# Unread TensorE products in three pauses of a two-layer transformer kernel

### What is the reference?

```python
x = L0_attn_x                                   # (8, 512, 128), f32
xn = _layernorm(x)
x = x + _L0_attn_ref(xn, ...) + _L0_ffn_ref(xn, ...)
xn = _layernorm(x)
x = x + _L1_attn_ref(xn, ...) + _L1_ffn_ref(xn, ...)

# L0: causal softmax attention; experts weighed by how often each is chosen
scores = einsum('bthd,bshd->bhts', q, k * softmax_scale) + causal_mask
out = einsum('bhts,bshd->bthd', softmax(scores), v) @ Wout + bout

# L1: full attention with a penalty from a gate g = sigmoid(x @ Wg + bg)
penalties = res(g_i, g_j) * clip((s - 2) ** (1 - g) + 2 - abs(i - j), 1e-32, 1)
probs = softmax(q k' / sqrt(HEAD_DIM) + log(max(penalties, 1e-32)))
ctx = probs @ v
# L1 network: a shared expert, and the best 2 of 8 routed experts for each token
```

### Which lines change?

`keep_busy` issues n matrix products of a 128x128 f16 identity with 128x512 f16 columns that lie in SBUF (the mask in layer 0, part of the split stream in layer 1). They write a PSUM bank that a later product starts afresh, nothing reads what they write, and they carry no semaphore. 28 stand in layer 0 behind the value product of sequence 0; 24 in layer 1 at the same place, ahead of the gate row; 9 in layer 1 behind the first score tile, ahead of the first penalty transpose.

```diff
 CHUNKS = ((0, 2), (2, 8))
+BUSY = (28, 24, 9)
 LOADS_EARLY, LOADS = 5, 20
...
+                def keep_busy(bank, n):
+
+                    full = mask_q[:, :, :].rearrange("p k q -> p (k q)") if l == 0 else xsplit[:, 0, (B - 1) * S:B * S]
+                    for _ in range(n):
+                        mm(bank, ident16[:, :], full, start=True, stop=True)
+
                 pe.wait_ge(consts, 3)
                 turn_tiles(l, 0)
                 turn_tiles(l, 1)
...
                     gate_logits(l, b)
                 values(0)
+                keep_busy(banks[0], BUSY[l])
                 if l == 1:
                     gates_row(0)
                     pe.wait_ge(ze_ok, 1)
 
                 def turn_ahead(p):
 
+                    if l == 1 and p == 1:
+                        keep_busy(banks[2], BUSY[2])
                     if l == 1 and p % 2 == 1:
                         turn_penalty(0, p // 2)
                     b = p + (2 if l == 1 else 5)
```

### What did one profiled run look like?

One profiled execution on the slowest core, in us unless ns is written; L12 is line 12 of the kernel. 1 busy time (PEld: TensorE's weight loads), 2 busy tenths in 40 slices (PEclk: granted clock), 3 DMA queues, 4 the chain that ended last, 5 costly groups with the idle time before them and its releaser, 6 DMA issues.

```text
span 1169.3 us, 22864 instructions
## 1 busy us (share of the span) xinstructions
PE 1019.6 (87%) x8504; PEld 448.0 (38%) x8504; DVE 873.8 (75%) x1315; ACT 766.0 (66%) x1077; POOL 451.0 (39%) x673
## 2 busy tenths in 40 slices
PE   3788888888877896768989999999999999899996
PEld 2523332333232453622222222222222222699865
DVE  4667766777776598698878888888888761588877
ACT  1146655666665312656868888888888767799985
POOL 2023333334333880130444644242424232177750
PEclk9569998999998898559989999999999999999998
DMA  6302092112200440310120403030303102333335
GB/s 171 117 2 71 23 86 85 54 53 85 85 22 26 127 144 29 98 36 2 37 64 20 118 20 109 15 105 19 101 22 98 28 28 82 112 92 95 92 104 155
DMA packets 98365, 82.88 MB, mean 71 GB/s; under 512 B 22385, under 2 KB 90737, under 8 KB 98257
## 3 DMA queue, kind: packets, MB, share of 16 engines
q1 hardware_dynamic: 78288, 70.92, 21.1%
q0 software_dynamic: 4544, 9.38, 2.4%
q10 hardware_dynamic: 15424, 1.11, 1.6%
HBM read 38.24 MB, written 34.49 MB: 62 GB/s over the span
## 4 chain that ended last, share of the span: by engine, by line
PE 68%; DVE 22%; ACT 3%; issue 3%; ACTq 1%; DMA 1%; SPq 1%; DVEq 0%; POOL 0%
PE av L1644 16%; DVE mx L1176 13%; PE ring L1610 10%; PE ring L1562 8%; PE ring L1598 6%; PE ring L1810 4%; PE misc L1506 4%; PE ring L1752 3%; PE ring L1825 3%; PE misc L1489 2%; DVE parts L1122 1%; PE ring L1786 1%; PE av L1427 1%; PE ring L1571 1%; PE misc L1454 1%
## 5 line engine op out<-in xcount | busy, mean ns | idle before, releaser
L1176 DVE TENSOR_REDUCE mx<-ring 128x2 f32<-128x1024 f32 (+2 forms) x448 | 504.7, 1146 | 130.8 <-PE ring L1562 128.2
L903 ACT ACTIVATE probs<-ring 128x1024 f32<-128x1024 f32 (+1 forms) x448 | 427.8, 963 | 211.2 <-PE ring L1598 111.9
L1644 PE MATMUL av<-probs,wx 128*32 128x512 f32 (+3 forms) x2048 | 237.8, 549 | 3.6 <-ACT av_s L757 1.8
L1598 PE MATMUL ring<-qst,kst 32*128 32x512 f16 (+3 forms) x1024 | 170.9, 353 | 54.3 <-DVE mx L1176 50.7
L532 POOL TENSOR_SCALAR_AFFINE_SELECT probs<-probs 128x256 f32<-128x256 f32 x256 | 101.6, 409 | 261.5 <-ACT probs L903 260.2
L1562 PE MATMUL ring<-kst,qst 32*128 32x128 f16 (+3 forms) x1408 | 172.4, 311 | 7.1 <-DVE mx L1176 6.9
L1610 PE MATMUL ring<-lp,fold 128*64 128x512 f16 x1024 | 162.5, 398 | 0.0
L1562 PEld LDWEIGHTS ring<-kst,qst 32*128 32x128 f16 x1408 | 52.8, 95 | 203.7 <-issue 162.9
L678 POOL DMA_INDIRECT routed_y<-pw,probs x78 | 87.7, 1124 | 46.3 <-DVE pw L1370 23.5
L645 POOL TENSOR_TENSOR big<-big,lp_hi 128x512 f16<-128x512 f32 x32 | 37.8, 1181 | 175.2 <-ACT lp_hi L803 175.1
L1598 PEld LDWEIGHTS ring<-qst,kst 32*128 32x128 f16 x1024 | 43.3, 92 | 112.0 <-DVE mx L1176 97.8
(11 more groups left out here) (226 smaller groups left out, 1479.0 us busy)
## 6 DMA issues: line engine op xcount, KB each, us to landing
qk_parts<-parts SPq DMA_DIRECT2D x48, 256.0 KB, 2.7
qst<-qk_parts SPq DMA_DIRECT2D x64, 128.0 KB, 2.5
kst<-qk_parts SPq DMA_DIRECT2D x64, 128.0 KB, 2.6
probs<-slot_rows SPq DMA_DIRECT2D x39, 130.0 KB, 2.2
slot_rows<-w_rows SPq DMA_DIRECT2D x26, 193.5 KB, 2.7
weight_halves<-lp SPq DMA_DIRECT2D x8, 512.0 KB, 3.0
lp<-lp_hi SPq DMA_DIRECT2D x16, 256.0 KB, 3.8
lp<-big SPq DMA_DIRECT2D x16, 256.0 KB, 4.6
```

Source lines behind the costliest of these rows:

```text
L903: nc.scalar.activation(dst, src, ACT.Exp, scale=1.0 / (QK_SCALE * QK_SCALE)).then_inc(a["exp_ok"], 1)
L1176: vec.tensor_reduce(dst, src, AX.X, ALU.max).then_inc(a["m_ok"], 1)
L1598: return mm(pair[:, h, to], kst[rows[h], i, k], qst[rows[h], i, q], **flags)
L1644: mm(av[32 * j:32 * j + 32, q:q + width], vexp[:, b % 2, kb, HG * g + j, :], t[:, h, at:at + width], start=quad == 0, stop=quad == NI[l] / ...
```

### What were the times without the change?

| | |
|---|---|
| time, median of 3 runs | 1175.9 us (1168.71 to 1177.81) |
| the profiled execution | 1171.04 us, its span 1169.3 us |
| busy share of the span | TensorE 87%, VectorE 75%, ScalarE 66%, GpSimd 39% |
| the chain that ended last | TensorE 68%, VectorE 22%, ScalarE 3% |
| mean granted TensorE clock | 0.923 |
| granted clock, 26 to 28, 28 to 30, 30 to 32 us | 1.00, 0.90, 0.50 |
| granted clock, 64 to 68, 76 to 78, 78 to 80 us | 0.50, 0.66, 1.00 |
| granted clock, 464 to 466, 466 to 468, 468 to 471 us | 1.00, 0.62, 0.50 |
| granted clock, 518 to 522, 522 to 526, 526 to 530 us | 0.50, 0.68, 1.00 |

### What was predicted before the run?

The prediction took TensorE at half clock to bound much of both prologues. About 2.5 us saved in layer 0 and 3 in layer 1 sum to 5.5, from 1175.9 to about 1170 us, range 1159 to 1177.

### What happened to the run time?

The edit saved 0.69% of the run time.

| | before | changed |
|---|---|---|
| median of 20 executions | 1174.22 us | 1169.79 us |
| shortest and longest | 1168.07, 1177.81 | 1156.06, 1177.42 |
| span of the profiled execution | 1169.3 us | 1169.5 us |
| its mean granted clock | 0.923 | 0.936 |

The ratio is 0.9931, 95% interval 0.9904 to 0.9959: some 5 to 11 us shorter. The ratio leaves out the five longest executions of the changed kernel and none of the kernel before, so it leans towards a gain: over all 20 the medians differ by 4.4 us, 0.4%, and the means by 5.7 us, 0.5%.

A forecast was written before the change was run, and what follows sets the result against it.

The forecast's parts named there:

- That the products fit the pauses: Both prologues: at full clock 28 products take 6.4 us of 7.18, 24 take 5.5 of 6.11, 9 take 2.1 of 3.12.
- The warned case: Both prologues: clock already down when products begin, they take twice as long, about 10 us delay, 1186 us; slower by over 1%: 0.05.
- That the clock falls about 4 us behind layer 0's pause: Layer 0's prologue: transposes and gate products hardly hold full clock for long, so it falls some 4 us after the pause.
- layer 0's term: Layer 0's prologue: about 1.0 us saved on eight transposes, 0.8 on each of two gate product batches, about 2.5 us in all.
- That the gain hangs on how long the clock stays up behind the pause: Both prologues: gain depends on how long the clock stays up afterwards; if through both prologues, some 15 us go.
- That layer 1 gives about 3 us: Layer 1's prologue: gate row about 1.0 us, two transpose sets 0.5 each, one gate product batch 0.8, about 3 us.
- That the sum is 5.5 us: Whole kernel: layer 0's 2.5 us and layer 1's 3 us give 5.5 us, from 1175.9 to about 1170 us.

### Why was the prediction right in its time and wrong in where it comes from?

**The main cause.** The kernel got faster by 0.4% in the medians of 20 executions (1169.79 us against 1174.22) and by 0.7% in the ratio (0.9931, 0.9904 to 0.9959), because the 28 products in layer 0's pause keep TensorE at 2.4 GHz into the transposes, gate products and first score tiles behind the pause. With these products alone the kernel took 1167.35 us against 1172.9 (ratio 0.9959, 0.9922 to 0.9995); in its trace layer 0 ran 24 us at half clock instead of 47.8, and the first weighing of values started at 60.78 us instead of 69.35. With 14 products instead of 28, which leave 4.16 us of the pause empty, the clock fell at 36.4 us, the weighing started at 69.44 and the ratio was 1.0022 (0.9992 to 1.0051).

**That the products fit the pauses: right.** The forecast gave the 28, 24 and 9 products 6.4, 5.5 and 2.1 us at full clock, from a row of the same shape. They took 6.21, 5.34 and 2.12, and left 0.84, 0.94 and 1.67 us of idle time. The warned case, products at half clock that push the prologue back, came in no trace.

**That the clock falls about 4 us behind layer 0's pause, since the same work had not raised it before: wrong as a rule.** This is the step that failed. The forecast read from the kernel before that TensorE, busy from 40 to 44 us with transposes and gate products, stood at half clock, and concluded that this work would not hold a full clock for long. But it was a row of a clock already down. With the clock up behind the pause, it stayed up for 10.9 us of the same work in the trace with layer 0's products alone (to 46.2 us), and for 11.0 us in a second trace of the changed kernel (to 46.8). Only in the first trace of the changed kernel did it fall about as forecast, 2.6 us behind the pause (at 39.3). So layer 0's term, 2.5 us in the forecast, was 8.6 and 8.1 us in the first two. In the third it was 0.3 us against the kernel before, and 1.4 against a trace that began as late as this one and had no products in layer 0 (first weighing at 69.06 us against 70.50). By the time of the kernel with that part alone the term is about 4.8 us (0.4% of 1172.9), with an interval of 0.6 to 9.1 that holds the 2.5 too.

**That the gain hangs on how long the clock stays up behind the pause: right.** Three executions began late: their first weight products took 3.75 us, where the other traces have 2.51 to 2.73. With no products in layer 0 the clock fell at 32.3 us and the first weighing started at 70.50; in the changed kernel it fell at 39.3, and the weighing started at 69.06; with layer 0's 28 products and nine more among the transposes it fell at 49.4, and the weighing started at 63.47. Why it fell at 39.3 us in one trace of the changed kernel and at 46.8 in the other is open; the late start may be the reason, but no run separates it. The start itself differs between these two traces of one kernel: the first weight products took 3.75 and 2.60 us. By the Trainium skill, "TensorE: Matmul & The Clock Gate", section "What's actually happening", the watch over TensorE's activity runs freely and is not reset when a kernel starts. The two lengths fit that, though the rows of the granted clock have 1.00 over them in both traces.

**That layer 1 gives about 3 us: too much in the time.** The mechanism is there: the gate row took 1.13 us instead of 2.04, the clock stayed up to 483 us instead of 466.5 (12 us behind the first pause, where the forecast had 9), and from the layer's first transpose to its fourth penalty transpose 2.5 us were gained in the changed kernel and 1.7 with layer 1's products alone. But with them alone the time did not fall measurably (ratio 1.0010, 0.9983 to 1.0037, so at most 2 us gained). A part went back into a wait: the second penalty transpose then waits 3.42 us for VectorE, 1.59 before. Another went as the layer's first weighing came to run at half clock, 1.88 us in the changed kernel and 1.93 with layer 1's products alone instead of 1.06: up to the sixth penalty transpose only 1.0 and 0.1 us were left. From the layer's first transpose to the end of the span the four traces with products in layer 1 take 712.3 to 714.9 us, the four without 713.5 to 715.5.

**That the sum is 5.5 us: right as a number by luck, from offsetting errors.** Layer 0's term was too small in two of three traces, and layer 1's was too large. By the medians of 20 executions 4.4 us were gained, by the ratio 8; on another chip the same kernel had a ratio of 0.9975 (0.9939 to 1.0010). These intervals overlap, and the size is not known better than that.

**What the forecast did not have: the scatter.** The changed kernel's executions lie between 1156.06 and 1177.42 us, those before between 1168.07 and 1177.81. Two sources are seen. One is layer 0's prologue, where the gain was 1.4 us in one trace and some 8 in two. The other is not the change's: between layer 0's first weighing and layer 1's first transpose the same instructions took 380.8, 386.4 and 394.4 us in three traces, at a mean granted clock of 0.94, 0.92 and 0.90, and the last two ran the same program there; five more traces have 385.2 to 388.7. One trace of each kernel could therefore not show a gain of this size: the first pair had spans of 1169.3 and 1169.5 us.

### What carries over to other kernels?

Where a pause takes TensorE's clock down and TensorE bounds the work behind it, unread products can be worth their trouble, but they must reach to the end of the pause: 28 of them gained, and 14, which left 4.16 us of the pause empty, gained nothing. Look for the wait that ends the steps behind the pause; where it is another engine's, as at layer 1's second penalty transpose here, a clock that stays up is returned as idle time. And read the mean granted clock of every execution beside its time before trusting one pair of traces.

### What did the runs show of the hardware?

That the same work can run long at either clock was not expected. In the kernel before, transposes, gate products and the first score tiles filled TensorE from 36 to 52 us (busy 16.00 of 16.00 us) at 1.2 GHz without raising it. With layer 0's products alone the same instructions ran at 2.4 GHz for some 11 us (35.3 to 46.2 us). They did not hold the clock for good: it fell at 46.2 us though TensorE was busy without a gap from 36.9 to 46.3 us, and in the first trace of the changed kernel it fell in the midst of them, at 39.3 us. What sets that moment is open. In both the kernel before and the one with layer 0's products alone the clock came back only after the weighing had begun, at 77.4 us and at 70.2 us, 8.0 and 9.4 us behind its first product.
